# Cross attention over 6404 context rows: 512-column maximum tiles in four PSUM places, the shift handed over in halves, and dense products moved into the blocks

### Which function is being tuned?

```python
def _L0_xattn_ref(q, kv, mem, w_q, w_kv, w_concat):     # 16 heads of 8, one key and value head for all
    c = jnp.concatenate([mem, kv], axis=1)
    qh = (q @ w_q).reshape(B, L, 16, 8).transpose(0, 2, 1, 3)
    kvp = c @ w_kv
    k, v = (kvp[..., :8], kvp[..., 8:])
    attn_score = jnp.einsum('bhid,bjd->bhij', qh, k) / np.sqrt(8)
    attn_prob = jax.nn.softmax(attn_score, axis=-1)
    out = jnp.einsum('bhij,bjd->bhid', attn_prob, v)
    out = out.transpose(0, 2, 1, 3).reshape(B, L, D)
    return out @ w_concat
```

### Which lines change?

The maximum is taken in 104 tiles of up to 512 columns for a block, in four places that rotate over tiles, shift transposes and layer 1 jobs in one fixed order. One or more tiles follow each of the two score tiles of a chunk, until chunk 48; the weighing of chunk c-1 still stands behind both. The shift is made in two halves of four heads: half A is turned at chunk 28 and copied by ScalarE; half B is turned behind the first tile of the block after next and copied by VectorE. The next block's scores wait only for their own half. The negated maxima are kept twice, by block parity. In the lead-in, the stacked queries lose their second rounding step on VectorE: TensorE subtracts the high part in PSUM and ScalarE copies the result; block 0's tiles contract over 128 partitions with zeros in the lower half. The small values product of mamba's stage becomes five jobs of the lead-in. Of the 27 layer 1 jobs, four stay in the lead-in and 23 go into the blocks, two in a block, at chunks 12 and 38.

```diff
@@ mamba: the values product goes @@
                 pe.wait_ge(keys.w_loaded, 16)
                 pe.wait_ge(xpad_ready, 2)
-                keys.values(pe, w_kv, range(0, 12))
                 pe.wait_ge(z_used, 2)
...
                 keys.make(pe, 7)
-                keys.values(pe, w_kv, range(12, NCH))
                 pe.wait_ge(keys.rep_ready, 2)
                 pe.wait_ge(b_moved, 16 * 2 * GROUPS)
-                pe.wait_ge(keys.v_taken, 1)
                 pe.wait_ge(keys.k_done, keys.LATE)
...
                 keys.halve(dve, 7)
-                keys.take_values(dve)
@@ context_attention @@
-    WIDE = 2 * HALF
-    RANGES = [(c0, min(WIDE, CTX - c0)) for c0 in range(0, CTX, WIDE)]
+    RANGES = [(c0, min(HALF, CTX - c0)) for c0 in range(0, CTX, HALF)]
     NR = len(RANGES)
-    UNITS = HB * NR
+    TILES = HB * NR
+    PLACES = 4
+    LAG = 1
...
-            max_ps = k.ps("max_ps", [P, 2, WIDE], tmp)
+            max_ps = k.ps("max_ps", [P, PLACES, HALF], tmp)
...
+            TURN_AT, LAST_AT, FIRST_TURN = 28, 48, 66
+            FEW = 3
+            first = [(0, u) for u in range(FIRST_TURN + 1)] + [(0, "A")] + [(0, u) for u in range(FIRST_TURN + 1, TILES)]
+            def border(b):
+                return [(b + 1, 0), (b, "B"), (b + 1, 1), (b + 1, 2)] if b + 1 < NB else [(b, "B")]
...
+                todo = list(range(FEW, TILES)) if b + 1 < NB else []
+                count = len(todo)
+                for c in range(NCH):
+                    now = ([], [])
+                    if todo and c < LAST_AT:
+                        for j in range(2):
+                            n = (count * (2 * c + j + 1)) // (2 * LAST_AT) - (count * (2 * c + j)) // (2 * LAST_AT)
+                            now[j].extend((b + 1, u) for u in todo[:n])
+                            del todo[:n]
+                        if c == TURN_AT:
+                            now[1].append((b + 1, "A"))
+                    if late_jobs and c in (12, 38):
+                        job_at[b * NCH + c] = late_jobs[0]
+                        now[1].append(("job", late_jobs.pop(0)))
+                    if c == NCH - 1 and b + 1 < NB:
+                        now[1].extend(border(b + 1))
...
+            def max_tile(pe, blk, u):
+                h, (c0, n) = u // NR, RANGES[u % NR]
+                if blk == 0:
+                    queries, keys = q_first[:, h * P:(h + 1) * P], k.key_stack[:, c0:c0 + n]
+                else:
+                    queries, keys = q_stack[rows(blk), blk // 2, h * P:(h + 1) * P], k.key_stack[rows(blk), c0:c0 + n]
+                nc.tensor.matmul(bank((blk, u))[:, 0:n], queries, keys, start=True, stop=True).then_inc(tile_ready, 1)
...
+            def subtract_high(pe, i):
+                pe.wait_ge(q_high, i + 1)
+                nc.tensor.matmul(q_bank(i), k.minus_low[:], q_rows(i), start=False, stop=True,
+                                 skip_group_check=True).then_inc(q_minus, 1)
...
-            def attend(pe, blk, with_max):
-                pe.wait_ge(q_ready, blk + 1)
-                u = 0
+            def attend(pe, blk):
                 for c in range(NCH):
                     for j in range(JOBS):
                         e = c * JOBS + j
+                        if c == 0:
+                            pe.wait_ge(shift_ready["AB"[j]], blk + 1)
                         if not (blk == 0 and e < 3):
                             pe.wait_ge(exp_done, blk * EXPS + e - 2)
                         nc.tensor.matmul(score_ps[:, e % 3, :], k.key_stack[rows(blk), c * P:(c + 1) * P],
                                          q_stack[rows(blk), blk // 2, j * HALF:(j + 1) * HALF], start=True,
                                          stop=True).then_inc(score_ready, 1)
-                    if with_max and c <= LAST:
-                        max_unit(pe, blk + 1, u)
-                        u += 1
-                    if c >= 1:
-                        weigh(pe, blk, c - 1)
-                    elif blk > 0:
-                        weigh(pe, blk - 1, NCH - 1)
-                    if with_max and c in after_weighing:
-                        max_unit(pe, blk + 1, u)
-                        u += 1
-                    if with_max and c == NCH - 2:
-                        turn_shift(pe, blk + 1)
+                        for item in items_at[blk * NCH + c][j]:
+                            issue(pe, item)
+                        if j == 1 and c >= LAG:
+                            weigh(pe, blk, c - LAG)
+                        elif j == 1 and blk > 0:
+                            weigh(pe, blk - 1, NCH - LAG + c)
...
             def maximum(dve, blk, u):
                 h, r = u // NR, u % NR
-                dve.wait_ge(unit_ready, blk * UNITS + u + 1)
-                nc.vector.tensor_reduce(partial[:, h, r:r + 1], max_ps[:, u % 2, 0:RANGES[r][1]], AX.X,
-                                        ALU.max).then_inc(unit_used, 1)
+                dve.wait_ge(tile_ready, blk * TILES + u + 1)
+                nc.vector.tensor_reduce(partial[:, blk % 2, h, r:r + 1], bank((blk, u))[:, 0:RANGES[r][1]],
+                                        AX.X, ALU.max).then_inc(tile_used, 1)
```

More of the change, by code:

```diff
@@ L350, in make @@
         nc.tensor.matmul(self.bank(r), k.wk_rep[:], k.ctx_T[:, c0:c0 + n], start=True, stop=True).then_inc(self.k_made, 1)
[L352 to L362, removed]
     def high_on_act(self, act, r):
@@ L786, in context_attention @@
             EXPS = NCH * JOBS
+            val0_jobs = [(c, min(13, NCH - 1 - c)) for c in range(0, NCH - 1, 13)] + [(NCH - 1, 1)]
+            key_jobs = [(c0, min(HALF, CTX - c0)) for c0 in range(0, CTX, HALF)]
+            val_jobs = [(c, min(4, NCH - 1 - c)) for c in range(0, NCH - 1, 4)] + [(NCH - 1, 1)]
+            VAL0, KEYS = len(val0_jobs), len(key_jobs)
+            NJOBS = VAL0 + KEYS + len(val_jobs)
+            EARLY_JOBS = VAL0 + 4
+            HELD = 4
+            late_jobs = list(range(EARLY_JOBS, NJOBS))
+            TURN_AT, LAST_AT, FIRST_TURN = 28, 48, 66
[3 more added lines that the diff above has]
+                return [(b + 1, 0), (b, "B"), (b + 1, 1), (b + 1, 2)] if b + 1 < NB else [(b, "B")]
+            items_at = []
+            job_at = {}
+            for b in range(NB):
+                todo = list(range(FEW, TILES)) if b + 1 < NB else []
[14 more added lines that the diff above has]
+                        now[1].extend(border(b + 1))
+                    items_at.append(now)
+            order = first + border(0) + [x for now in items_at for half in now for x in half]
+            place = {x: i for i, x in enumerate(order)}
             def rows(blk):
@@ L807, in max_unit, with bank @@
[L807 to L815, removed]
-                ins.then_inc(shift_turned, 1)
+            def bank(item):
+                return max_ps[:, place[item] % PLACES, :]
@@ new lines, in turn_shift, with issue @@
+            def turn_shift(pe, blk, half):
+                first_head = 0 if half == "A" else 4
+                pe.wait_ge(parts_ready, 2 * blk + (1 if half == "A" else 2))
+                for h in range(4):
+                    ins = nc.tensor.transpose(bank((blk, half))[0:2, h * P:(h + 1) * P],
+                                              part2[:, blk % 2, first_head + h, :].bitcast(F32), k.ident[:])
+                ins.then_inc(shift_turned, 1)
+            def issue(pe, item):
+                free_place(pe, item)
+                if item[0] == "job":
+                    layer1_job(pe, item[1], bank(item))
+                elif item[1] in shift_ready:
+                    turn_shift(pe, *item)
+                else:
+                    max_tile(pe, *item)
@@ L818, in q_bank, with take_shift @@
+            def take_shift(eng, copy, blk, half):
+                eng.wait_ge(shift_turned, 2 * blk + (1 if half == "A" else 2))
+                lo = HALF_P * (blk % 2) + TERMS
+                cols = slice(0, HALF) if half == "A" else slice(HALF, BLK)
+                copy(q_stack[lo:lo + 2, blk // 2, cols], bank((blk, half))[0:2, :]).then_inc(shift_ready[half], 1)
             def q_bank(i):
-                return (score_ps[0:SPAN2, i % 4, :] if i % 4 < 3 else acc_ps[0:SPAN2, :]) if i < HB else score_ps[0:SPAN2, i % 2, :]
+                if i < HB:
+                    return score_ps[:, i % 4, :] if i % 4 < 3 else acc_ps[:]
+                return score_ps[:, i % 2, :]
@@ L849, in job_bank, with layer1_job @@
             def job_bank(i):
                 return acc_ps[:] if i % 2 else score_ps[:, 2, :]
-            FIRST_JOB = 8
-            HELD = 3
+            def layer1_job(pe, i, to):
+                if i < VAL0:
+                    c, m = val0_jobs[i]
+                    n = P if c < NCH - 1 else TAIL
+                    for j in range(m):
+                        ins = nc.tensor.matmul(to[0:n, j * HD:(j + 1) * HD], k.ctx_T[:, (c + j) * P:(c + j) * P + n],
```

(132 more changed lines are left out.)

88 lines of the change are left out of this document (39 added, 49 removed).

### Where does the old version spend its time?

One profiled execution on the slowest core, in us unless ns is written; L12 is line 12 of the kernel. 1 busy time (PEld: TensorE's weight loads), 2 busy tenths in 40 slices (PEclk: granted clock), 3 DMA queues, 4 the chain that ended last, 5 costly groups with the idle time before them and its releaser, 6 DMA issues. The chain is left out here.

```text
span 2253.6 us, 38636 instructions
## 1 busy us (share of the span) xinstructions
PE 2100.2 (93%) x15240; PEld 995.6 (44%) x15240; DVE 1590.2 (71%) x2158; ACT 1319.3 (59%) x2189; POOL 120.0 (5%) x156
## 2 busy tenths in 40 slices
PE   8777999999999999999999999899589997999898
PEld 5223343333333333333333333477533333777755
DVE  4997578898888988889888882223778873444335
ACT  4232157777777777777777778533247773333421
POOL 1560000000000000000000000000200010000000
PEclk7898599999999999999999999899779999999989
DMA  4110000000000000000000000011000000000011
GB/s 135 56 65 0 0 1 1 1 1 1 1 1 1 1 1 1 1 1 1 1 1 1 1 1 1 13 33 35 1 1 1 0 0 0 1 1 0 1 33 33
DMA packets 22978, 24.59 MB, mean 11 GB/s; under 512 B 5728, under 2 KB 20224, under 8 KB 22576
## 3 DMA queue, kind: packets, MB, share of 16 engines
q1 hardware_dynamic: 21648, 20.44, 3.0%
q10 hardware_dynamic: 1184, 2.10, 0.2%
HBM read 21.81 MB, written 0.59 MB: 10 GB/s over the span
## 5 line engine op out<-in xcount | busy, mean ns | idle before, releaser
L959 DVE TENSOR_REDUCE sb_max_partial<-ps_max_ps 128x1 f32<-128x1024 f32 (+1 forms) x896 | 958.1, 1107 | 110.1 <-PE ps_max_ps L802 104.4
L950 ACT ACTIVATE sb_probs<-ps_score_ps 128x512 f32<-128x512 f32 (+1 forms) x1632 | 885.3, 595 | 237.9 <-PE ps_score_ps L922 195.2
L802 PE MATMUL ps_max_ps<-sb_key_stack,sb_q_stack 64*128 64x512 f32 (+1 forms) x1664 | 608.5, 443 | 21.7 <-DVE sb_max_partial L959 9.1
L922 PE MATMUL ps_score_ps<-sb_q_stack,sb_key_stack 64*128 64x512 f32 x1632 | 592.5, 442 | 1.9 <-issue 0.4
L903 PE MATMUL ps_acc_ps<-sb_probs,sb_val_ones 128*32 128x256 f32 x6528 | 521.4, 391 | 0.9 <-ACT sb_probs L950 0.4
L922 PEld LDWEIGHTS ps_score_ps<-sb_q_stack,sb_key_stack 64*128 64x128 f32 x1632 | 241.0, 185 | 281.1 <-ACT sb_probs L950 266.3
L802 PEld LDWEIGHTS ps_max_ps<-sb_key_stack,sb_q_stack 64*128 64x128 f32 x1664 | 256.9, 188 | 159.1 <-DVE sb_max_partial L959 135.3
L903 PEld LDWEIGHTS ps_acc_ps<-sb_probs,sb_val_ones 128*32 128x32 f32 x6528 | 128.4, 108 | 293.0 <-ACT sb_probs L950 218.6
L1654 DVE TENSOR_REDUCE sb_s_max_partial<-ps_s_max_ps 128x1 f32<-128x512 f32 x256 | 170.2, 690 | 42.5 <-PE ps_s_max_ps L1579 35.7
L1644 ACT ACTIVATE sb_s_probs<-ps_s_score_ps 128x1024 f32<-128x1024 f32 x128 | 131.0, 1024 | 49.0 <-PE ps_s_score_ps L1616 46.6
L1871 DVE TENSOR_SCALAR_CACHE_REDUCE sb_x_scores<-ps_x_score_ps 128x1024 f32<-128x1024 f32 (+1 forms) x56 | 62.1, 1111 | 80.7 <-PE ps_x_score_ps L1812 80.7
(11 more groups left out here) (279 smaller groups left out, 1738.7 us busy)
## 6 DMA issues: line engine op xcount, KB each, us to landing
sb_val<-c_rows SPq DMA_DIRECT2D x16, 512.0 KB, 3.7
sb_e_w<-L_ffn_rW SPq DMA_DIRECT2D x30, 128.0 KB, 2.0
sb_e_w<-L_ffn_W_T SPq DMA_DIRECT2D x24, 128.0 KB, 2.1
sb_ctx_T<-ctx_T SPq DMA_DIRECT2D x1, 1664.0 KB, 7.8
sb_ctx_T<-ctx_T ACTq DMA_DIRECT2D x1, 1538.0 KB, 8.7
sb_x_T<-x_T SPq DMA_DIRECT2D x1, 512.0 KB, 4.0
sb_x_tok<-x ACTq DMA_DIRECT2D x1, 512.0 KB, 11.0
sb_e_w<-L_ffn_sW SPq DMA_DIRECT2D x4, 128.0 KB, 3.7
```

The costliest lines, as they stand in the source:

```text
L802: ins = nc.tensor.matmul(max_ps[:, u % 2, a:a + n], q_stack[rows(blk), blk // 2, h * P:(h + 1) * P], k.key_stack[rows(blk), c0 + a:c0 + a ...
L922: nc.tensor.matmul(score_ps[:, e % 3, :], k.key_stack[rows(blk), c * P:(c + 1) * P], q_stack[rows(blk), blk // 2, j * HALF:(j + 1) * HALF] ...
L950: nc.scalar.activation(probs[0:n, c % 3, j * HALF:(j + 1) * HALF], score_ps[0:n, e % 3, :], ACT.Exp).then_inc(exp_done, 1)
L959: nc.vector.tensor_reduce(partial[:, h, r:r + 1], max_ps[:, u % 2, 0:RANGES[r][1]], AX.X, ALU.max).then_inc(unit_used, 1)
```

### What were the times without the change?

| | us |
|---|---|
| median of 3 runs (lowest, highest) | 2249.99 (2240.22, 2252.94) |
| profiled execution, its own time | 2255.29 |
| span of its profile | 2253.6 |
| first reduction of block 0's maxima starts | 202.4 |
| first score tile of block 0 starts | 306.8 |
| VectorE's shift copy of block 0, of block 15, start | 304.5, 1367.7 |
| last score tile of block 15 starts | 1430.7 |
| mean granted TensorE clock, whole span | 0.952 |
| the same from 202 to 235, 235 to 270, 270 to 302 us | 0.88, 0.50, 0.77 |
| the same from 307 to 377 us | 1.00 |
| busy from 307 to 377 us: PE, VectorE, ScalarE | 69.0, 61.1, 54.2 |

### Did it help?

The kernel now needs 3.7% less time.

The changed kernel takes 2161.63 us in the median of 4 runs (2161.12 to 2162.04), against 2245.1 us (2237.77 to 2252.94) for the kernel before, measured on the same chips: a ratio of 0.9628, 95% interval 0.9589 to 0.9666. That is 83.5 us less, and 49 us less than the predicted 2211.

A forecast was written before the change was run, and what follows sets the result against it. VectorE was taken to set the blocks' pace after the change. Blocks -15, jobs +8, lead-in -20 and mamba's stage -12 sum to -39 us, so about 2211 us, range 2180 to 2245.

The forecast's parts named there:

- The pace of the blocks after the change: Blocks: VectorE sets the pace with 0.69 us reductions, 68.5 to 71.5 us a block against 70.9; -15 us in all.
- The border: Between blocks: VectorE's idle 5.7 us mostly won, most of it given back to narrower reductions; -1 us a block.
- The jobs in the blocks: Blocks: 23 dense jobs take TensorE about 1 us each, four places hide part; +8 us.
- The lead-in: Before the blocks: 104 us falls to 84, with VectorE's 104 tiles about 70 us and fewer dense jobs; -20 us.
- Mamba's stage: Mamba's stage: VectorE's 14.5 us wait for the values product goes, other waits give part back; -12 us.
- The other side: Blocks: small waits at each tile make a block 73.5 us, +39 us, about 2257 us; slower by over 0.5% 0.06.

### Why was the prediction wrong?

**The main cause.** The largest part of the gain, 47.2 of 93.3 us between the two profiles, is in the blocks, and it is what is left of 69.7 us after 22.5 us went to the dense jobs that were moved in. The 69.7 us come from TensorE's side: it no longer waits for VectorE to free a place, and fewer of its maximum columns are made without score columns beside them. Before, TensorE waited 80.8 us in 800 for VectorE to free a place, and VectorE 97.6 us for TensorE's tiles and transposes; after, TensorE's waits for tile places were 2.8 us. The runs on the way, with the time of one block (from one border to the next):

| kernel | blocks, us | difference | one block |
|---|---|---|---|
| kernel before | 1123.9 | | 70.8 |
| its maximum tiles in four places of 512 columns, nothing else | 1091.1 | -32.8 | 68.6 |
| also the border's new handover (first tiles of the next block ahead of it, shift in halves); behind the weighing single tiles of 260 columns in place of units of 1024 | 1060.9 | -30.2 | 66.6 |
| tiles behind each score tile in place of pairs, none behind the weighing | 1054.2 | -6.7 | 66.2 |
| 23 jobs moved into the blocks: the changed kernel | 1076.7 | +22.5 | 68.4 |

A block without jobs is made up of 51 chunks of 1.235 us, 63.0 us in all of these kernels, and of what comes on top. At the border this is 1.2 us before and 1.5 us with the new handover, which adds some 0.8 to 1.0 us where half A is turned. The maximum matmuls that stand without a score tile beside them add, with the waits in front of them, 6.6 us before, 4.4 to 4.5 with four places, about 1.2 in the third kernel of the table and about 0.9 in the fourth. Of the 6.6 us, 3.3 are left when VectorE reads only half of each unit: those are TensorE's own, at 0.23 us for each 512 columns, and the other 3.3 us a block, about 50 in 15 blocks, are its waits for places.

So by these sums, which are estimates from a few blocks of each trace, about 50 us of the gain are waits and about 35 are matmuls that found a partner or became narrow, less 15 to 20 us that the handover costs TensorE. The waits have a run of their own (with VectorE's reductions halved the blocks of before lost 50.5 us); the matmuls' part and the handover's were not run apart. The 63.0 us were not touched: the last block, which makes no maximum, has chunks of 1.23 us too, with two exponentials of ScalarE in each (five of them in a row took 3.05 us, 0.61 each).

Apart from the blocks, the comparison of the two profiles shows 28.0 us won in the lead-in and 17.4 us ahead of it.

**The pace of the blocks after the change.** The prediction had VectorE set it, at 68.5 to 71.5 us a block, for a gain of 15 us before the jobs; the gain was 69.7 us. This is the step that failed, and with it the silent assumption that TensorE's own time in a block and its waits for places would give nothing. It took a 512-column reduction at 0.66 to 0.69 us, its duration in another stage less some 30 ns. The duration was right (683 ns mean), but a reduction adds less than that when it follows another. Here are the groups of VectorE between 400 and 1200 us, before and then after; behind the bar stand the busy us of the group and the mean ns of one:

```profile
L959 DVE TENSOR_REDUCE sb_max_partial<-ps_max_ps 128x1 f32<-128x1024 f32 x544 | 645.8, 1221 | 69.2 <-PE ps_max_ps L802 65.0
```

```profile
L1008 DVE TENSOR_REDUCE sb_max_partial<-ps_max_ps 128x1 f32<-128x512 f32 x1137 | 702.8, 683 | 46.4 <-PE ps_max_ps L837 45.3
```

702.8 / 1137 = 0.618 us is what a narrow reduction adds, and 645.8 / 544 = 1.187 us a wide one, so two narrow ones cost 4% more than one wide. A block's 104 reductions are 987.9 / 16 = 61.7 us and not 66 or more. And VectorE was not the pace of the changed blocks: with half of each reduction left out the changed blocks shrank by 3.1 us only, where the same cut shrank those of before by 50.5 us. The Trainium skill, VectorE: DVE Perf Modes, The DRAIN you can't avoid, has a next operation wait for the pipe to empty after each one, with the exception that one that is not held starts earlier. The trace agrees with the exception: a reduction is 683 ns long and adds 618 ns.

**The border.** The prediction took VectorE's idle 5.7 us there as mostly won and then spent on narrower reductions. The idle time did shrink, to 2.6 us, but this is VectorE's, and TensorE paces: its three chunks at the border take 2.18 + 1.39 + 1.33 = 4.9 us before and 2.65 + 1.23 + 1.33 = 5.2 us after, with 0.8 to 1.0 us more where half A is turned at chunk 28. In TensorE's queue the handover costs time. Whether it pays in the stretch behind, because VectorE comes to the next block with tiles waiting and so frees places sooner, is not shown. With four places and the old border a pair behind the weighing cost its chunk 0.67 us, of which 0.46 are the two matmuls' own, so at most about 0.2 us a pair was left to win. The kernels with the new handover have no such pair: a 260-column tile in its place cost 0.11 us.

**The jobs in the blocks.** Predicted at +8 us, because four places would hide part of them. With all jobs back in the lead-in the blocks took 22.5 us less: 0.98 us for each of 23, nothing hidden, since TensorE's queue is the pace and a job stands in it. The lead-in lost 6.4 us to them only, so the move costs 15.8 us: without it the kernel took 2145.9 us. This term failed too: +8 us was taken for a cost of 22.5.

**The lead-in.** Predicted at -20 us, from VectorE's load of about 70 us and fewer dense jobs; it was -28.0. The size was near, the reason was at most half of it. With the contraction of block 0's tiles put back to 64 partitions, and nothing else, the lead-in of the changed kernel took 100.4 us, only 4.0 less than before, and the kernel 2185.8: in the changed kernel 24 us are the clock's. TensorE's granted clock there was 0.50 to 0.55 with 64 partitions and 0.81 to 0.83 with 128, of which half are zeros. The prediction had the clock's fall in view and gave the change no part in it. The number of partitions alone does not decide the clock, though. In the kernel before, whose tiles use 64, the lead-in ran at 0.72 and took 104.4 us; with VectorE's reductions halved it ran at 0.95 and took 75.2, and with four places at 0.81 and took 90.9. What joins VectorE's pace, the other work in TensorE's queue and the clock here stays open. The Trainium skill, TensorE: Matmul & The Clock Gate, Part 1: The HAM clock gate (the "warmup" mystery), says that the throttled state is the default and that activity releases it. TensorE's busy time does not tell the runs with 64 and 128 partitions apart: it is 29.9 and 29.2 of 30 us, and the busier one had the lower clock.

**Mamba's stage.** Predicted at -12 us, from VectorE's wait of 14.5 us for the values product. The multiplication behind that wait moved from 54.0 to 41.0 us, 13.0 earlier, and the stage ended 15.9 us earlier. About 3 us of the 15.9 come from the execution that was profiled: in two runs that leave this stage as it was before, it ended at 186.9 and 187.0 us and not at 189.9. This step was right; no run has the product's move alone.

**The other side.** A block of 73.5 us, with a wait at every tile, did not come about: from VectorE's copy of half B in block 0 (259.1 us) to that in block 15 (1275.8) a block takes 67.8 us, where the same measure gave 70.9 before.

### What carries over to other kernels?

Where two engines hand tiles to each other through two buffers, the busy share hides what the waits cost: TensorE showed 789 of 800 us busy and still lost 3.3 us of each 70.8 to places. Take the time from one repeating instruction to the next instead, put both directions of the wait in one table, and halve the work of one engine in a run to see what hangs on it. Ask of each matmul whether another runs beside it, for one that stands alone is paid in full. A variant that puts a part back has to be checked for what it moves besides: here the pieces behind the weighing were no longer those of the kernel before. For the cost of one more small instruction take busy time over count from a dense stretch, not the duration of one; and work that is moved into a stage whose pacing engine has to do it costs its full length.

### What was not expected of the hardware?

- Maximum tiles over 64 partitions, in the run that puts them back, left TensorE at 0.50 to 0.56 of its clock from 205 to 286 us although it was busy throughout; the same tiles over 128 partitions, half of them zeros, were granted 0.81 to 0.83, and the kernel won 24.1 us by it. In the blocks, where matmuls over both halves of the partitions run side by side, the clock was 1.00. But in the lead-in of the kernel before, also over 64 partitions, it was 0.95 on the mean once VectorE's reductions were halved, and 0.72 with whole ones.
- A score tile and a maximum tile on the two halves of the partitions start within 0.02 us of each other, and such pairs follow at 0.33 us (818.70 and 819.03), while a tile without a partner adds 0.23 us (1.46 against 1.23 us for a chunk), and one of 260 columns 0.11 us: a pair costs 0.33 and not 0.46 us.
- Reductions of 512 columns last 683 ns and add 618 ns of busy time each; those of 1024 columns last 1221 and add 1187.
